# Storing expert tiles whole and gathering their rows inside the attention stage

**Trace summary.** How to read it: one execution, slowest core, us unless ns; L and a number is a source line. 1 busy time by engine, 2 the same in 40 slices (tenths; PEclk the granted TensorE clock), 3 DMA queues, 4 the chain that set the end, 5 groups by cost and what they waited for, 6 DMA issues and landing times. The chain is left out here.

```text
span 1670.1 us, 32500 instructions
## 1 busy us (share of the span) xinstructions
PE 1169.8 (70%) x9338; PEld 896.7 (54%) x9338; DVE 1016.8 (61%) x3199; ACT 748.3 (45%) x1699; POOL 649.1 (39%) x621
## 2 busy tenths in 40 slices
PE   3995333078785005998998349998999987189995
PEld 2884222067664004777676215555555655178885
DVE  5777555245443344687888527888888886255662
ACT  3661111044332015777776225666656655144441
POOL 2774777647777510000000041233333433314443
PEclk9997555589998557999999669999999998589998
DMA  5112111566553530000000011111111110465550
GB/s 135 43 33 47 54 53 53 96 162 165 151 152 95 176 85 13 14 13 19 13 13 7 14 45 15 14 23 29 30 32 26 32 26 27 112 188 167 161 165 27
DMA packets 142796, 113.74 MB, mean 68 GB/s; under 512 B 31619, under 2 KB 132102, under 8 KB 142726
## 3 DMA queue, kind: packets, MB, share of 16 engines
q1 hardware_dynamic: 128134, 80.73, 19.5%
q0 software_dynamic: 14592, 32.17, 5.6%
HBM read 68.83 MB, written 39.82 MB: 65 GB/s over the span
## 5 line engine op out<-in xcount | busy, mean ns | idle before, releaser
L2282 POOL DMA_INDIRECT results_b<-tile_y,tile_index x156 | 156.0, 1000 | 71.2 <-issue 46.1
L2152 PE MATMUL bank<-tile_down,tile_hidden 128*128 128x128 f32 x1232 | 163.5, 277 | 0.2 <-issue 0.2
L2152 PEld LDWEIGHTS bank<-tile_down,tile_hidden 128*128 128x128 f32 x1232 | 158.4, 193 | 8.4 <-issue 0.3
L1578 ACT ACTIVATE d_prob<-d_prob 128x512 f32<-128x512 f32 x128 | 80.1, 626 | 153.7 <-DVE d_prob L1296 153.5
L1646 POOL MEMSET d_keys<- 128x8192 f32 x1 | 6.9, 6924 | 360.7 <-POOLq L259 360.7
L1882 POOL DMA_INDIRECT rows_b<-route_row,route_index x128 | 122.7, 959 | 49.9 <-issue 46.3
L2282 POOL DMA_INDIRECT out_dram<-tile_y,tile_index x76 | 80.5, 1059 | 135.6 <-DVE tile_y L2251 118.3
L2138 PE MATMUL bank<-tile_x_rest,tile_w_high 128*128 128x512 f32 x230 | 105.8, 460 | 16.3 <-DVE tile_x_rest L2234 11.5
L1447 PEld LDWEIGHTS bank<-ident,d_prob 128*128 128x128 f32 x512 | 55.2, 144 | 107.7 <-ACT d_prob L1578 64.7
L1447 PE MATMUL bank<-ident,d_prob 128*128 128x128 f32 x512 | 84.8, 289 | 26.7 <-ACT d_probT L1585 26.1
L2124 PE MATMUL bank<-ident,tile_rows 128*128 128x128 f32 x232 | 38.7, 292 | 84.8 <-DMA tile_rows<-rows_b 57.7
(11 more groups left out here) (305 smaller groups left out, 3216.5 us busy)
## 6 DMA issues: line engine op xcount, KB each, us to landing
tile_rows<-rows_b SPq DMA_DIRECT2D x39, 260.0 KB, 3.0
tile_rows<-rows_e SPq DMA_DIRECT2D x19, 514.0 KB, 4.1
tile_up<-L_ffn_expert_wv_dram SPq DMA_DIRECT2D x19, 512.0 KB, 3.4
combine_got<-results_b SPq DMA_DIRECT2D x16, 512.0 KB, 4.7
tile_up<-L_ffn_W_dram SPq DMA_DIRECT2D x39, 128.0 KB
tile_down<-L_ffn_W_dram SPq DMA_DIRECT2D x39, 128.0 KB, 2.4
tile_down<-L_ffn_expert_proj_dram SPq DMA_DIRECT2D x19, 256.0 KB, 2.8
x_rows<-x_dram SPq DMA_DIRECT2D x8, 512.0 KB, 7.2
```

The source lines that it names most:

```text
L1578: nc.scalar.activation(prob[:, n % 4, :], prob[:, n % 4, :], ACT.Exp, scale=SCALE).then_inc(powered.sem, 1)
L2152: last = nc.tensor.matmul(tiles(bank_y[b], r), tiles(hidden[:, b, j, :], r), down_w[:, q, j, :], start=j == 0 and r == 0, stop=j == NK - 1 ...
L2282: pool.indirect_dma_start(moe.dst[:, :], bass.IndirectOffsetOnAxis(ap=index[q][r][:, 0:1], axis=0), y[:, q, r, :], None).then_inc(sent[q], 16)
```

**Starting point.**

| | before |
|---|---|
| time, median of 3 runs | 1677.07 us (1672.91 to 1678.17) |
| profiled execution | 1671.78 us, span 1670.1 us |
| granted TensorE clock, mean | 0.858 |
| busy PE / DVE / ACT / POOL | 70% / 61% / 45% / 39% |
| tile stage of B, first to last scatter | 350.6 to 552.9 us |
| `combine`, first load to last GpSimd sum | 560.0 to 594.4 us |
| stage C, `c_norm_rstd` written | 22 times, 620.1 to 946.8 us |
| stage C from 700 to 750 us | PE busy 45.71 us, DVE 39.91, ACT 37.50, POOL 0 |

**Computes.**

```python
# x: 128 batches x 64 positions x 128 channels (8192 tokens), float32
x = x + retention(_layernorm(x), ctx_1024)      # stage A
x = x + ffn8(_layernorm(x))                     # stage B
x = x + decoder(_layernorm(x), ctx_1024)        # stage C
x = x + attention16(x); x = x + moe4(x)         # stages D, E (norms inside)

def ffn8(xf):                    # E, H, TOPK = 8, 256, 2
    topk_scores, topk_idx = jax.lax.top_k(xf @ Wg, TOPK)
    p = softmax(topk_scores)                    # weights of the two experts
    # y = sum over the two chosen experts e of p_e * (silu(xf @ W1[e]) @ W2[e])

def decoder(y, Z):
    y = layernorm(y + self_attention(y), g1, beta1)
    y = layernorm(y + cross_attention(y, Z), g2, beta2)
    h = relu(y @ w1 + b1)                       # 128 -> 512
    return layernorm(y + h @ w2 + b2, g3, beta3)
```

**Patch.** The tiles of B are stored whole, in the order in which they are computed, by SyncE; the indirect scatter goes. The router keeps each row's slot (`k.slot`), and the plan turns it, once the sizes of the experts are known, into the row's place in `results_b` (`k.result_at`). `combine` is gone. In stage C GpSimd gathers the two results of each row, eight indirect DMAs of 128 rows for a group; VectorE adds them to `x` and takes the statistics. The first norm joins the chain of the other norms, so stage C has one more step, and `statistics("C")` only loads constants.

```diff
 class Norms:
-    N = 3 * GR
+    N = 4 * GR
-    def settle(self, dve, s):
+    def settle(self, dve, s, used, used_at):
...
+        dve.wait_ge(used.sem, used_at)
         dve.wait_ge(self.guessed.sem, self.guessed.at(s))
...
 def phase_c(m, k, dram):
-    DEPTH = 6
+    DEPTH = 7
...
+            def add_results(t, b):
+                if not live(t):
+                    return
+                x = k.x[:, group(t), :]
+                dve.wait_ge(gathered[b], (t - b) * 16 * GR + 32 * GR)
+                for i in range(2):
+                    v.tensor_tensor(x, by_tile(got[:, b, i, :]), x, ALU.add).then_inc(summed.sem, 1)
+                    dve.wait_ge(summed.sem, summed.at(t, i + 1))
+                dve.sem_inc(added, 1)
+                for r in range(GR):
+                    last = norms.take(3, r, k.x[:, bass.ds(t * GR + r, 1), :])
+                last.then_inc(summed.sem, 1)
+
-            def step(s, odd):
-                even = 1 - odd
+            def step(now, even):
+                s, odd = now - 1, 1 - even
                 unit_y2(s - 4)
...
                 shift_x(s - 5)
+                add_results(now, even)
                 last = finish(own, s - 1, 0, rows1[:, even, :], y[:, even, :], own_out, lambda: None)
...
-                norms.collect(dve, s)
-                norms.settle(dve, s)
+                norms.collect(dve, now)
+                norms.settle(dve, now, normed, normed.at(s))
...
             def norm(t, b):
                 act.wait_ge(own_out.sem, own_out.at(t - 2))
+                act.wait_ge(done.sem, done.at(t))
...
+                    last = nc.scalar.activation(tiles(y[:, b, :], r), k.x[:, bass.ds(t * GR + r, 1), :],
+                                                ACT.Identity, bias=norms.away[:, i], scale=norms.rstd[:, i])
...
                 relu(s - 4, 1)
+                norm(s, odd)
                 if live(s - 2):
                     cross.power(act, s - 2)
...
-                norms.guess(act, s)
-                norm(s, odd)
+                norms.guess(act, now)
...
+        @block.gpsimd
+        def _(pool):
+            indexed.start(pool)
+            def step(s, b):
+                if not isinstance(s, int) or s >= 2:
+                    pool.wait_ge(gathered[b], (s - b) * 16 * GR)
+                pool.sem_inc(begun, 1)
+                nc.gpsimd.tensor_copy(index[b][:, :, :], k.result_at[:, :, group(s)]).then_inc(indexed.sem, 1)
+                pool.wait_ge(indexed.sem, indexed.at(s))
+                pool.wait_ge(summed.sem, summed.at(s - 2))
+                pool.sem_inc(begun, 1)
+                for i in range(2):
+                    for r in range(GR):
+                        pool.indirect_dma_start(tiles(got[:, b, i, :], r), None, dram["results_b"][:, :],
+                                                bass.IndirectOffsetOnAxis(ap=index[b][:, i, r:r + 1], axis=0)
+                                                ).then_inc(gathered[b], 16)
+            pipelined(pool, 0, step, peeled=4)
...
 def plan(m, moe, split=False):     # now over 128 partitions; +16 VectorE operations for result_at
+        if moe.top == 2:
+            link(v.tensor_scalar(moved[:, :], n[:, :], float(GT), -float(CAP), ALU.mult, ALU.add))
+            for e in range(1, E):
+                link(v.scalar_tensor_tensor(found[:, :, :], k.slot[:, :, :], float(e * CAP),
+                                            moved[:, e - 1:e].unsqueeze(2).broadcast_to([P, 2, RT]), ALU.is_ge,
+                                            ALU.mult))
+                link(v.tensor_tensor(shifted[:, :, :],
+                                     shifted[:, :, :] if e > 1 else k.slot[:, :, :], found[:, :, :], ALU.add))
+            v.tensor_copy(k.result_at[:, :, :], shifted[:, :, :])
...
 def run_tiles(...):                # for the eight-expert block only (not gated)
+            def store(t, q):
+                sp.wait_ge(finished.sem, finished.at(t))
+                sp.dma_start(moe.dst[bass.ds(t * GT, GT), :].rearrange("(r p) c -> p r c", p=P), y[:, q, :, :]
+                             ).then_inc(stored[q], 16)
             def step(s, q):
                 load_weights(s, q)
                 load_rows(s, q)
+                store(s - 4, q)
...
-def combine(m, k, moe):            # the whole stage
```

More of the change, by code:

```diff
@@ L255, in statistics, with _ @@
     nc = m.nc
+    if phase == "C":
+        loaded = m.sem("stats_C_loaded")
+        with nc.Block() as block:
+            @block.sync
+            def _(sp):
+                with nc.allow_non_contiguous_dma(reason="columns of small vectors"):
+                    for t, src in k.loads:
+                        sp.dma_start(t, src).then_inc(loaded, 16)
+            @block.scalar
+            def _(act):
+                nc.scalar.preload_act_table_set("natural_log_exp_and_others")
+                act.wait_ge(loaded, 16 * len(k.loads))
+                prepare(nc, k, phase)
+        return
     twice = phase == "D"
@@ L553, in __init__ @@
         self.tmp = m.sb("c_norm_tmp", [P, 6, self.N])
-        self.done = m.count("c_norm_done", 8, NG + 6)
-        self.guessed = m.count("c_norm_guessed", 2, NG + 6)
+        self.done = m.count("c_norm_done", 8, NG + 7)
+        self.guessed = m.count("c_norm_guessed", 2, NG + 7)
     def at(self, i, r):
@@ L694, in phase_c @@
     hidden = m.sb("c_hidden", [P, NK, GT])
+    got = m.sb("c_got", [P, 2, 2, GT])
+    index = [m.sb(f"c_index{b}", [P, 2, GR], mybir.dt.int32) for b in range(2)]
+    gathered = [m.sem(f"c_gathered{b}") for b in range(2)]
+    added = m.sem("c_added")
+    begun, indexed = m.sem("c_begun"), m.count("c_indexed")
+    summed = m.count("c_summed", 3)
     f_rows = m.sb("c_f_rows", [P, 2, GT])
@@ L735, in _ @@
         def _(dve):
-            for c in (own.topped, cross.topped, own_out, cross_out, unit2, last_out, affine, shifted, done):
+            for c in (own.topped, cross.topped, own_out, cross_out, unit2, last_out, affine, shifted, summed, done):
                 c.start(dve)
@@ L940, in step @@
                 down(s - 4, 3)
-            pipelined(pe, 4, step)
+            pipelined(pe, 5, step)
         @block.scalar
@@ L952, in norm @@
                 act.wait_ge(own_out.sem, own_out.at(t - 2))
+                act.wait_ge(done.sem, done.at(t))
                 for r in range(GR):
-                    i = bass.ds(t * GR + r, 1)
-                    last = nc.scalar.activation(tiles(y[:, b, :], r), k.x[:, i, :], ACT.Identity, bias=k.away[:, i],
-                                                scale=k.rstd[:, i])
+                    i = norms.at(3, r)
+                    last = nc.scalar.activation(tiles(y[:, b, :], r), k.x[:, bass.ds(t * GR + r, 1), :],
+                                                ACT.Identity, bias=norms.away[:, i], scale=norms.rstd[:, i])
                 last.then_inc(normed.sem, 1)
@@ L961, in unit_y1 @@
                     return
-                act.wait_ge(done.sem, done.at(t + 1))
+                act.wait_ge(done.sem, done.at(t + 2))
                 act.wait_ge(affine.sem, affine.at(t - 1, 1))
@@ L1043, in __init__ @@
         self.best, self.widest = sb("best", [P, GR]), sb("widest", [P, GR])
-        self.plan_tables, self.plan_tiles, self.fill_spare, self.fill_ends = plan(m, moe, split=True)
+        self.plan_tables, self.plan_tiles, self.fill_spare, self.fill_ends = plan(m, k, moe, split=True)
         self.zeroed, self.made = m.sem("router_zeroed"), m.sem("router_made")
@@ L1727, in __init__ @@
         self.rows = E * self.CAP + self.spare * GT
-        self.dst_rows = top * TOK + (E + self.spare) * GT
+        self.dst_rows = top * TOK + (E + self.spare) * GT if top == 1 else self.NT * GT
 def fresh(kind):
@@ L1734, in fresh, with plan @@
     return Moe(4, 1, 4, True, True, C)
-def plan(m, moe, split=False):
+def plan(m, k, moe, split=False):
     nc = m.nc
@@ L1745, in plan @@
     end_row = sb("end_row", [1, E], mybir.dt.int32)
-    steps_512 = sb("steps_512", [1, RT // GR])
+    steps_512 = sb("steps_512", [P, RT // GR])
     tile_no = sb("tile_no", [1, NT])
-    over = sb("over", [1, E, RT // GR])
-    total, n, start, jump = sb("total", [1, E]), sb("n", [1, E]), sb("start", [1, E + 1]), sb("jump", [1, E])
+    over = sb("over", [P, E, RT // GR])
+    total, n, start, jump = sb("total", [P, E]), sb("n", [P, E]), sb("start", [P, E + 1]), sb("jump", [1, E])
+    shifted = sb("shifted", [P, 2, RT])
+    moved, found = sb("moved", [P, E]), sb("found", [P, 2, RT])
     ge, gj = sb("ge", [1, NT, E]), sb("gj", [1, NT, E])
@@ L1768, in work_out @@
         v.tensor_copy(end_row[:, :], moe.end[0:1, :]).then_inc(ended, 1)
-        link(v.tensor_tensor(total[:, :], moe.end[0:1, :], moe.base[0:1, :], ALU.subtract))
+        link(v.tensor_tensor(total[:, :], moe.end[:, :], moe.base[:, :], ALU.subtract))
         dve.wait_ge(made, 3)
-        link(v.tensor_tensor(over[:, :, :], total[:, :].unsqueeze(2).broadcast_to([1, E, RT // GR]),
```

(46 more changed lines are left out.)

**Effect.** The edit saved 5.0% of the run time.

The kernel with the change takes 1592.52 us (1586.80 to 1595.88) against 1676.06 us before (four runs by now): ratio 0.9502, 95% interval 0.9477 to 0.9528, or 83.5 us less. The forecast was 1642 us, range 1612 to 1668.

| stretch | before, us | after, us | difference |
|---|---|---|---|
| start to first load of B's sorted rows | 334.8 | 335.7 | +0.9 |
| to the start of the last scatter / last store | 218.1 (552.9) | 163.8 (499.5) | -54.3 |
| to the first load of C's constants | 47.8 (600.7) | 4.1 (503.6) | -43.7 |
| to the first norm settled in C | 19.4 (620.1) | 31.4 (535.0) | +12.0 |
| C, first to last norm settled | 326.7 (946.8) | 335.4 (870.4) | +8.7 |

What follows compares the result with a forecast made beforehand. GpSimd's scatters were taken to pace the tile stage, and VectorE to be nearly saturated in stage C. Terms -40 - 43 - 2 + 19 + 27 + 4 = -35 us gave 1642 us, range 1612 to 1668.

Steps and rivals of the forecast that it cites:

- Tile stage: Tile stage without the scatter: 39 tiles at about 4.1 us, some 160 us, so 40 us less.
- Collecting stage: Collecting stage and the gap before it, from the last scatter to about 597 us: removed, 43 us less.
- Start of stage C: Before stage C's first norm: a group's eight gather issues, landing, addition and norm chain add about 19 us.
- The 2 us: Statistics stage of C: it keeps its wait for constants, so gives back only about 2 us.
- Step of stage C: Stage C: 2.5 us more VectorE work holds TensorE's next transposes, 1.7 us a step, 27 us over 16.
- VectorE's waits as slack: Stage C step of 18.1 us: VectorE waits 2.1 us for self scores, 0.6 for the guess; nearly saturated.
- The plan's added operations: In the plan: 16 added operations cost about 4 us.
- disturb each other: Rival, stage C: longer VectorE chain and gathers disturb each other; step grows 4.5 us, 72 in all, 1687 us; slower: 0.08.

**Why the prediction was wrong.**

The direction was right, the size was not: 34 us were forecast and 83.5 measured, so the time fell below the stated range.

**The main cause of the gain is that GpSimd no longer scatters the tiles' results.** With whole stores by SyncE put into the kernel before by themselves, and the collecting stage kept (it then adds rows in tile order, without sorting them back), the kernel took 1611.25 us against 1673.79, 59 us less by the ratio (54 to 63). Before, GpSimd's scatters started 1.3 us apart (202.3/155), four to a tile: 5.2 us a tile, and 202 us from first to last. The results themselves came 4.90 us apart on average, as they could run ahead by four buffers, and GpSimd still scattered for 17.6 us after the last. With two of the four scatters left out, a tile took 3.68 us, though each issue took as long and the buffers were as many. VectorE's wait for landed scatters, which the profile named for 80.7 us, was in the main a wait for their issue: at the last tile it ended 1.4 us after GpSimd had finished issuing the scatter that was waited for. The Trainium skill, DMA: Bandwidth & Descriptors, section SWDGE vs HWDGE vs iDMA, says that for GpSimd's DMAs software on that engine computes the descriptors, while for SyncE's and ScalarE's hardware does; the trace agrees as far as it shows the time that an issue takes, 0.96 us of GpSimd for 128 rows against 0.40 us of SyncE for 512.

**Tile stage, forecast 40 us less.** The mechanism was right, and the term was too small: I took 4.1 us for each of 39 tiles, from the first 50 us. The first tiles are slower in both kernels (4.02 us over the first ten intervals before; after, 3.97 over the first twelve and 3.82 over the 26 behind them), and I took the four result buffers for not yet full, while VectorE waited 5.3 us for them in that window. A tile took 3.87 us, and the stretch from the first load of rows to the last scatter or store went from 218.1 to 163.8 us, 54.3 less.

**Collecting stage, forecast 43 us less.** Right: 43.7 us from the start of the last scatter or store to the first constant of stage C.

**Start of stage C, forecast 19 us more and 2 back.** Too large by 5: from the first load of a constant to the first settled norm it took 31.4 us instead of 19.4, 12 more. The first gather starts at 519.0 us, VectorE adds at 530.5, and the norm is settled at 535.0: 16.0 us in place of 19, and VectorE's work on constants, which took place ahead of the first norm before, now runs beside the gathers. The 2 us did not come back: from the first load of a constant to VectorE's first instruction of stage C it took 14.4 us before and 14.8 after.

**Step of stage C, forecast 1.7 us more, 27 in all. This is the step that failed.** I had called VectorE nearly saturated, and its longer chain of norms a hold on TensorE's next transposes. (I had also taken a step at 18.1 us, from counts in 200 us; by its starts it was 17.72.) The step grew by 0.14 us, from 17.72 to 17.86 (0.2 when the slow first and the short last of the ten steps are left out), and the stage by 8.7 us with one more step in it. The added VectorE work was sized well (688 ns an addition, 281 ns a statistic). I missed that the diff also takes the first norm of a group, which ScalarE applies, out from behind the guess, ScalarE's first estimate of the inverse roots, which waits for VectorE's variances. Before, a ring closed there each step: VectorE's statistics and variance, ScalarE's guess, the norm, TensorE's transposes and scores, VectorE's next maxima. Work on VectorE ahead of the variance lengthens that ring. Put into the kernel before by itself, the 2.5 us of work made the step 20.9 us and the time 1722.46 us, 49 us slower; with the norm also moved ahead, the step was 18.0 us and the time 1669.04. In the changed kernel, putting the norm back behind the guess made the step 20.94 us and the time 1630.08 instead of 1592.52; placed late, but ahead of the guess, it took 1591.38. So the step would have grown by some 3 us, nearly twice what I took, had the norm stayed, and with the norm moved it grew by almost nothing. The Trainium skill, Perfetto Trace Analysis, section Tensor Engine Instruction (MATMUL, LD_WEIGHTS), calls ScalarE, VectorE and GpSimd strictly first in, first out; the trace agrees: in the changed kernel with the norm put back, a norm whose table VectorE had written at 689.1 us started only at 707.67, behind a guess that had waited 3.22 us.

**VectorE's waits as slack.** I read its 2.1 us of waiting for the self scores as room for work. It was a part of the ring: with the work alone it grew to 3.0 us a step. Once the ring was open, it really was room, and shrank to 3.4 us in 190 us of steps.

**The plan's added operations, forecast 4 us more.** Too large by 3: the tile stage began 0.9 us later.

**The rest.** 3.3 us were won behind stage C, all in stage D: from its first matmul on `d_keys` to the last scatter into `rows_e` it took 450.2 us before and 446.9 after. In the six other kernels, none of which changes stage D any further, the same stretch took 448.7 to 450.5 us in five profiled executions and 460.5 in one, so 3.3 us is within what executions differ by.

**What to carry to other kernels.**

Before counting an engine's wait as slack, follow it round: if what it waits for waits, through other engines, for this engine's last operation, added work can lengthen the step by all of its length (here 2.5 us of work, 3.2 us of step). In a software pipeline the place of an operation in an in-order engine's step matters as much as its duration: one whose inputs are ready belongs ahead of one that waits, never behind it. And where a wait names the landing of indirect DMAs, look first at how closely the issuing engine's issues follow each other: if it does nothing else, their number sets the pace.

**What was not expected of the hardware.**

GpSimd's gathers and VectorE did not visibly disturb each other in stage C. A gather's issue took 0.947 us beside a VectorE that was busy for 168 of 190 us, a scatter's 0.958 before, and VectorE's additions took 688 ns, like the 684 ns of its other 128x512 additions.

With half of the scatters a tile took 3.68 us, with whole stores 3.89, though neither was held back by GpSimd. The difference lies in TensorE's waits for the rows of its tiles: from 352 to 480 us, some 33 tiles, it waited 0.4 us for them with half of the scatters, 5.3 us with whole stores alone and 6.0 us in the changed kernel. The whole stores move twice the result bytes, and from 350 to 450 us the DMA engines were 0.78 to 0.81 busy with whole stores alone against 0.62 to 0.65 with half of the scatters; whether that is what delays the rows was not isolated.

A gap of 3 us a step ahead of TensorE's transposes went with a lower granted clock of TensorE: 0.92 on average over the 190 us of steady steps with the norm behind the guess, a mean of both levels, and 1.00 with the norm ahead of it, in both pairs of kernels. The eight matmuls that make the self scores took 0.41 us each there instead of 0.29, and the four transposes of `c_y` 0.32 instead of 0.27. Both stand in the ring, so I estimate from these rows that about 1.1 of the 3 us by which those steps are longer is the clock; no run separates it.
